# A four-layer cross-attention and expert network on one Trainium2 core: VectorE's update of a batch in three slots, and a mask as bias of the exponential

### What is the reference?

```python
x = x + _L0_xattn_ref(_layernorm(x), ctx_1024, ctx_1024, mask_Bx1xSxS2_bk1, ...)
x = x + _L0_ffn_ref(_layernorm(x), ...)
x = x + _L1_xattn_ref(_layernorm(x), ctx_1024, mask_BxS2_ik0, ...)
x = x + _L1_ffn_ref(_layernorm(x), ...)
x = x + _L2_xattn_ref(ctx_1024, _layernorm(x), ctx_1024, mask_1x1xSxS2_bk0, ...)
...
# each of them: scores = q @ k.T / sqrt(8), masked to a large negative number,
# softmax over the 77 keys, times v; heads joined; the first and third also times Wo
```

### What was edited?

Three edits.

1. VectorE, all three attentions: `update` is cut in two, and `updated_stats` (statistics and aggregates) is made a function of its own. In a slot, the low parts (x, queries, values, last values) and `split_tops` come first; then statistics of an update made one slot earlier; then the update; then `norm`. In the second stage `norm` stays in slot 3, the update goes to slot 4, the statistics to slot 5. In the other two the update stays in slot 5, behind `values_in`, and the statistics go to slot 6.
2. The second stage's mask is no product any more: in `turned(u)` the key product starts the sum, and the exponential has a bias column `kbias[r, i, b]`, one value for a key of the piece.
3. These columns are made in the first expert stage, at step 48, by a fifth call of `turn_mask`: five products of 4 columns from the masks that were turned before, and one copy of 20 columns by ScalarE. They lie where the wide attention later keeps its sums.

```diff
-        xsum = sb("xsum", [P, XS])
-        xnm = sb("xnm", [P, XS])
-        xrd = sb("xrd", [P, XS])
+        xstat = sb("xstat", [P, 3 * XS])
+        xsum, xnm, xrd = [xstat[:, j * XS:(j + 1) * XS] for j in range(3)]
+        kbias = xstat[:, 0:NPC * B].rearrange("p (i b) -> p i b", b=B)
...
-            for b in range({F0: B, F1: 1, F2: 0}[f]):
+            for b in range({F0: B + 1, F1: 1, F2: 0}[f]):
                 place(f.turns, f.NK // 2 + 4 * b, ("k", b))
...
+                if b == B:
+                    a.activation(xstat[:, 0:NPC * B], src[:, 0:NPC * B], ACT.Copy).then_inc(mask_in, 1)
+                    return
...
-                    a.activation(pT[u % 4][r, :], bank(2 + u % 2)[r, :], ACT.Exp).then_inc(p_ready, 1)
+                    if l == 1:
+                        if u == 0:
+                            act.wait_ge(mask_in, masks_in(1, B))
+                        a.activation(pT[u % 4][r, :], bank(2 + u % 2)[r, :], ACT.Exp,
+                                     bias=kbias[r, i, u // UB:u // UB + 1]).then_inc(p_ready, 1)
+                    else:
+                        a.activation(pT[u % 4][r, :], bank(2 + u % 2)[r, :], ACT.Exp).then_inc(p_ready, 1)
...
                     v.tensor_tensor(xb, xb, y.rearrange("p (t d) -> p t d", d=D), ALU.add).then_inc(x_upd, 1)
+
+                def updated_stats(b):
                     dve.wait_ge(x_upd, B * l + b + 1)
...
                     for what, b in APLAN[l].get(n - 1, []):
-                        if what == "B":
-                            norm(b)
-                            if l == 1 and b % NP:
-                                update(b // NP)
-                        elif what == "j":
-                            update(b)
-                        elif what == "x":
+                        if what == "x":
                             x_low(f.index, b, bank(6))
...
+                    for what, b in APLAN[l].get(n - 3, []):
+                        if what == "B" and l == 1 and b % NP:
+                            updated_stats(b // NP)
+                    for what, b in APLAN[l].get(n - 2, []):
+                        if what == "B" and l == 1 and b % NP:
+                            update(b // NP)
+                        elif what == "j":
+                            updated_stats(b)
+                    for what, b in APLAN[l].get(n - 1, []):
+                        if what == "B":
+                            norm(b)
+                        elif what == "j":
+                            update(b)
...
             def turn_mask(l, b, dst):
+                if b == B:
+                    pe.wait_ge(mask_in, masks_in(1, B - 1))
+                    for i, (start, w) in enumerate(PIECES):
+                        at = start % KC
+                        ins = mm(dst[0:w, i * B:(i + 1) * B], spreadb[:, at:at + w], maskT[:, :, 0], start=True, stop=True)
+                    ins.then_inc(mask_ps, 1)
+                    return
...
-                    mm(dst, spreadb[:, at:at + w], maskT[:, mask_slot(l, b), :], start=True, stop=False)
+                    bare = l == 1
+                    if not bare:
+                        mm(dst, spreadb[:, at:at + w], maskT[:, mask_slot(l, b), :], start=True, stop=False)
```

More of the change, by code:

```diff
@@ L495, in build @@
                     13: ("cols", 0), 15: ("x", 3)}, LEFT, LEFT]
-        MASKS = [0, B, 2 * B]
+        MASKS = [0, B, 2 * B + 1]
         def masks_in(l, b):
@@ L1785, in attention @@
                                         ).then_inc(med_lo, 1)
-                return update, norm
+                return update, updated_stats, norm
             def feed(f, tail):
@@ L1834, in feed @@
                     for what, b in f.head.get(k, []):
-                        update, norm = tail
+                        update, updated_stats, norm = tail
                         if what == "B":
@@ L1839, in feed @@
                                 update(B - 1)
+                                updated_stats(B - 1)
                         elif what == "j":
                             update(b)
+                            updated_stats(b)
                     for what, b in f.head.get(k - 1, []):
@@ L2197, in turned @@
                     q = [qst(l, b)[:, 2 * p + j, :] for j in range(2)]
-                    mm(dst, spreadb[:, at:at + w], maskT[:, mask_slot(l, b), :], start=True, stop=False)
+                    bare = l == 1
+                    if not bare:
+                        mm(dst, spreadb[:, at:at + w], maskT[:, mask_slot(l, b), :], start=True, stop=False)
                     if i == 2:
-                        mm(dst, kst[:, b, p, GW - GAP:GW + GAP], q[0], start=False, stop=False)
+                        mm(dst, kst[:, b, p, GW - GAP:GW + GAP], q[0], start=bare, stop=False)
                         ins = mm(dst, kst[:, b, p, GW:GW + 2 * GAP], q[1], start=False, stop=True)
                     else:
-                        ins = mm(dst, key_piece(b, p, i), q[i // 3], start=False, stop=True)
+                        ins = mm(dst, key_piece(b, p, i), q[i // 3], start=bare, stop=True)
                     ins.then_inc(t_ready, 1)
```

### What did one profiled run look like?

How to read it: one execution, slowest core, us unless ns; L and a number is a source line. 1 busy time by engine, 2 the same in 40 slices (tenths; PEclk the granted TensorE clock), 3 DMA queues, 4 the chain that set the end, 5 groups by cost and what they waited for, 6 DMA issues and landing times.

```text
span 1605.7 us, 22012 instructions
## 1 busy us (share of the span) xinstructions
PE 1407.7 (88%) x7236; PEld 1113.6 (69%) x7236; DVE 1029.3 (64%) x2075; ACT 847.1 (53%) x1607; POOL 543.5 (34%) x880
## 2 busy tenths in 40 slices
PE   3899799799999999988899998779999989875992
PEld 3655567555788888755578886568878878765992
DVE  4445578744666666755467776567776877745773
ACT  1244566335555555433577775456655656533661
POOL 7632511512332233341212102242323343332674
PEclk7699899799999999989999999789999999986996
DMA  6130232120913333311033000120000000033963
GB/s 151 32 91 2 60 112 92 40 61 19 251 40 106 131 118 109 109 40 60 11 70 119 29 25 1 50 108 1 1 5 12 1 15 1 20 153 100 382 255 86
DMA packets 67791, 123.14 MB, mean 77 GB/s; under 512 B 10200, under 2 KB 43792, under 8 KB 66399
## 3 DMA queue, kind: packets, MB, share of 16 engines
q1 hardware_dynamic: 40495, 104.57, 19.7%
q10 hardware_dynamic: 24688, 12.70, 3.0%
q0 software_dynamic: 2496, 4.47, 0.8%
HBM read 82.61 MB, written 29.16 MB: 70 GB/s over the span
## 4 chain that ended last, share of the span: by engine, by line
PE 67%; DVE 12%; POOL 8%; issue 8%; DMA 2%; ACT 2%; ACTq 0%; POOLq 0%; SPq 0%; DVEq 0%
PE psum L1983 11%; PE psum L1985 11%; PE psum L1984 11%; PE psum L2219 5%; PE psum L2359 4%; PE psum L2360 4%; PE psum L2361 4%; PE psum L2454 3%; PE psum L2174 2%; PE psum L2175 2%; POOL y_dram L994 2%; PE psum L2198 1%; POOL slots_dram L963 1%; PE psum L2203 1%; PE psum L2008 1%
## 5 line engine op out<-in xcount | busy, mean ns | idle before, releaser
L1798 DVE TENSOR_TENSOR hhl<-psum,hhl 128x512 fp32r<-128x512 f32 x336 | 230.3, 686 | 85.0 <-ACT hhl L1273 82.9
L1273 ACT ACTIVATE hhl<-psum 128x512 fp32r<-128x512 f32 x336 | 199.4, 594 | 3.4 <-DVE psum L1794 3.2
L1983 PE MATMUL psum<-xh,wl 128*128 128x512 f32 x464 | 190.2, 410 | 3.2 <-DVE hhl L1798 2.5
L1984 PE MATMUL psum<-xl,wh 128*128 128x512 f32 x464 | 185.4, 400 | 0.0
L1985 PE MATMUL psum<-xh,wh 128*128 128x512 f32 x464 | 184.7, 398 | 0.0
L1062 POOL TENSOR_SCALAR shared<-shared,xrd 128x589 f32<-128x589 f32 x128 | 97.4, 762 | 234.7 <-DVE xrd L1886 234.3
L1263 ACT ACTIVATE psum<-psum 128x512 f32<-128x512 f32 x208 | 120.9, 582 | 72.3 <-PE psum L1985 71.0
L1345 ACT ACTIVATE hhl<-psum 128x512 fp32r<-128x512 f32 (+1 forms) x160 | 95.3, 596 | 117.6 <-PE psum L2454 116.3
L1685 DVE TENSOR_REDUCE topneg<-psum 128x8 f32<-128x616 f32 x96 | 76.3, 797 | 118.1 <-PE psum L2175 117.6
L2359 PE MATMUL psum<-hhl,wl 128*128 128x512 f32 x336 | 135.5, 403 | 12.8 <-DVE xn L1818 9.4
L1794 DVE TENSOR_TENSOR psum<-act_out,psum 128x512 f32<-128x512 f32 x128 | 89.0, 695 | 85.6 <-PE psum L1985 79.9
(11 more groups left out here) (399 smaller groups left out, 3659.1 us busy)
## 6 DMA issues: line engine op xcount, KB each, us to landing
w3late<-w_dram SPq DMA_DIRECT2D x24, 768.0 KB
abkb<-w_dram SPq DMA_DIRECT2D x18, 768.0 KB
w_dram<-shared SPq DMA_DIRECT2D x16, 768.0 KB, 5.8
shared<-comb_dram SPq DMA_DIRECT2D x10, 1024.0 KB, 4.6
slots_dram<-late ACTq DMA_DIRECT2D x1, 9792.0 KB, 36.7
shared<-comb_dram SPq DMA_DIRECT2D x24, 256.0 KB
late<-in_f_dram SPq DMA_DIRECT2D x8, 768.0 KB, 5.5
shared<-in_f_dram SPq DMA_DIRECT2D x8, 768.0 KB, 7.4
```

What stands on the lines that cost most here:

```text
L1273: a.activation(hh[k % 4], h_bank(f, k), ACT.Copy).then_inc(f.hh_done, 1)
L1798: v.tensor_tensor(hl[k % 4], h_bank(f, k), hh[k % 4].bitcast(f32), ALU.subtract).then_inc(f.h_ready, 1)
L1983: mm(dst, ll, rh, start=start, stop=False)
L1984: mm(dst, lh, rl, start=False, stop=False)
```

### How fast was the old version?

| | us |
|---|---|
| median of 3 runs | 1604.9 |
| lowest, highest | 1604.57, 1605.0 |
| the profiled execution | 1607.48 |
| its span | 1605.7 |
| PE busy | 1407.7 (88%) |
| DVE busy | 1029.3 (64%) |
| ACT busy | 847.1 (53%) |
| POOL busy | 543.5 (34%) |

### Faster or slower?

The kernel now needs 1.1% less time.

The kernel with the change took 1586.5 us, the median of 4 runs (1582.94 to 1593.55), against 1604.74 before (4 runs): ratio 0.989, 95% interval 0.9868 to 0.9911. The forecast was 1587.0, range 1581 to 1596. The profiled execution took 1584.89 us, span 1581.8. Two more measurements of the same kernel, on other chips, gave ratios of 0.9885 and 0.9856, 20.7 and 25.2 us under the kernel before beside them.

A forecast was written before the change was run, and what follows sets the result against it. TensorE, busy 87.5 of 92 us in the second attention, was taken as the bound, its waits lost in full. 7.5 + 1.9 + 4.3 + 5.0 - 0.3 = 18.4 us off, plus 0.6 for a low stretch: 1587.0 us, range 1581 to 1596.

The forecast's parts named there:

- Part 1: First and third attentions, slot 5: four TensorE waits for the last values fall from 2.13 to 0.25 us, 7.5 us gained.
- the slower rival: Later statistics delay normalisation; six transposes of batches 0 and 1 wait on GpSimd, low clock follows: 1608.7 us, chance 0.03.
- Part 2: Second attention, slot 4: update no longer ahead of the queries, 1.15 us in batch 1 and 0.75 in batch 2, 1.9 gained.
- Part 3: Low-clock stretches behind three of the six shortened waits go, one in the second attention: 4.3 us, 0 as other end.
- Part 4: Second attention: forty mask products go, less costs on ScalarE, GpSimd and weight loads: 5.0 us gained (0 to 9.2).
- The 0.4 for weight loads: Second attention: some nine slots lose about 0.05 us each, as L2203's 0.19 us load outlasts an L2175 of 0.14.
- the 0.6 that I added: Added to the forecast time: half of a low-clock stretch that the new 1.2 us wait on GpSimd may bring.
- Part 5: First expert stage: five added products of 4 columns and a 20-column copy cost 0.3 us (0 to 1.15).
- the clock is not regained: Rival: the grant stays low behind the shortened waits, 4.3 us are lost: 1591 us (1589 to 1593), chance 0.18.
- the mask was hidden: Rival, second attention: the 40 products only fill waits; 1592 us, 1596 with the clock lost too; chance 0.12 for both.
- another task still stands before L1669: Rival: the reordering on VectorE does not take effect, so parts 1 to 3 are lost: 1600 us, chance 0.03.
- the signs of being wrong: Slots of 1.89 us stay, transposes of batches 0 and 1 wait on GpSimd, or low-clock stretches keep their number elsewhere.

The follow-up runs named there:

- the kernel with one slot: Against the changed kernel: in the first and third attentions VectorE does a batch's update and statistics together in one slot; 1589.42 us, against 1584.4.
- the kernel with both masks: Against the changed kernel: the second attention keeps its mask products beside the exponential's bias, so the mask is added twice; 1590.37 us, against 1584.4.

### Why was the prediction right, and where it was not?

**Part 1** (7.5 us): right to 0.1. Four waits fell from 2.14 to 0.25. The statistics in slot 6 hold up nobody, and no transpose of batch 0 or 1 waits longer for GpSimd (the waits of the first and third attention, 2.0 and 1.5 us in batch 2, stood before as well), so the slower rival is out; the kernel with one slot shows the delay that it was made of.

**Part 2** (1.9): right. Alone the wait fell to 0.24 as forecast; with the mask gone too it is 0.45, the growth that part 4 counted as 0 for these slots.

**Part 3** (4.3): right where it looked, and far too narrow. Stretch by stretch, what stands behind the waits that went is the forecast: in the first attention two waits of 1.9 and then 1.7 us of clock (forecast 1.6), in the second 3.1 for parts 2 and 3 (3.0), in the third two waits of 1.9 and 1.7 (1.6). But I looked for the clock only there. The other 1.6 us of the first attention's 7.1 stand behind the untouched wait for GpSimd, and the kernel with the mask as bias alone, which changes nothing in that attention, has them too; the end of the third gives 1.6 back. For the change the table has -1.6 or -1.7 before 316 us, -1.5 behind the second attention and -2.5 to -5.1 behind 800 us, where matmuls take 0.39 us instead of 0.63 and nothing else differs. The last goes with the order of the third attention: every kernel that has it there gains 2.5 to 5.1 us behind 800, those without it 0.3 to 1.8. How much the clock gives in all can be estimated in two ways. The 26 to 29 us less at the low level, at half the speed, are 13 to 15 us. And of the 25.0 to 27.6 us that the table has from 80 us on, the waits (9.4) and the products (4.2) leave 11.4 to 14.0. Either way it is near half of the gain, where the forecast had 4.3 of 18.4.

**Part 4** (5.0): 4.2. The exponentials and the products, in the view of lines (min/median/max ns, times, forms):

```profile
L1196 ACT ACTIVATE shared<-psum,xstat x40: 676/687/698, 309.8 to 383.3; 128x512 f32<-128x512 f32 x32, 104x512 f32<-104x512 f32 x8
```

- The slots of 1.74 and 1.09 us came as forecast. But slot 7 of each batch (1.79 to 1.64) is held by VectorE's loop as well and gives 0.15, where I had counted 0.23, as do two or three others: 0.4 to 0.5 less.
- The 0.4 for weight loads did not appear: 1/8 gives 0.22, 1/2 and 1/3 0.21 and 0.20. At most 0.03 a slot in places where I had 0.05. Keeping the row made the sum worse, though the row itself stands (loads of 128 fp32 columns take 0.19 to 0.20 us after the change as well): what was wrong is that such a load must lengthen the slot. The rule of the Trainium skill, page "TensorE: Matmul & The Clock Gate", section "LDWEIGHTS (loading the stationary operand)", an estimate of 107 ns for such a load, would have given the better sum from a duration that the trace does not have.
- ScalarE: 0.687 us per exponential, 0.4 to 0.5 us on the path (forecast 0.75). The Trainium skill, "ScalarE: Activation LUTs", section "What ACT_TABLE_LOAD costs", says that a pointer operand adds some 93 ns; 687 against 597 agrees.
- GpSimd's wait: 1.18, forecast 1.2; slot 3/8 is 1.04 longer. No low clock followed in these traces, so the 0.6 that I added was not needed.
- Slot 0/2 is 0.7 longer with the change (3.18 for 2.45), by the clock.

**Part 5** (0.3): the five products are one group of 0.31 us. The stretch that holds them is not longer:

```profile
253.25 0.31 PE L2098 MATMUL psum<-late 77*128 77x4 bf16 x5
```

**The sum.** Attentions: forecast 18.7, measured 19.3 to 19.7 by the table, 18.3 to 18.4 with the cut at 803. Outside, the unforecast gain of 5.7 to 8.3 us met a start that was 1.1 to 2.0 us later up to 80 us and, in half of the runs, a lower clock: of the four runs of after, the two longest have a grant of 0.935 and 0.932 where the other two have 0.940. That the median came within 0.5 us of the forecast is partly luck: the two later measurements gain 3 and 7 us more than forecast, each against before beside it.

Of the other rivals, "the clock is not regained" and "the mask was hidden" fall by the table and by the kernel with both masks, and "another task still stands before L1669" by the timeline. Of the signs of being wrong none came: the slots of 1.89 us are 1.74, and the low-clock stretches did not keep their number (from 75 us on 23 in before, 17, 16 and 16 in the change).

### What carries over to other kernels?

A step that nobody needs soon goes behind the steps for which the next engine stands still, and cut in pieces no longer than the slack of a slot; that part could be forecast to 0.1 us from one trace here. Count for each slot what ends its loop before giving it the full price of a removed product, and when a matmul goes, look at what now waits one slot further on. Low-clock stretches were worth as much as the waits and products themselves, and a term for them should take in all of the program behind the change, untouched waits included, and reach to both sides; to tell a gain of 2 us here, compare lengths of stretches between two traces and not the medians alone.

### What did the runs show of the hardware?

- Two parts of a change that shorten waits in the same place are not additive through the clock: 2.9 and 3.1 us alone, 7.4 together; after a wait of 1.80 us the grant was 0.66 over 10 us, after 0.45 it was full.
- The same program with the same wait (2.14, 2.16) ran at 0.63 us a pass once and at 0.39 once.
- Behind three untouched waits (2.0, 2.5 and 1.95 us) the grant was 0.50, 0.50 and 1.00 in before and 1.00, 1.00 and 0.50 in the change.
- The first mask landed so that TensorE began at 18.0 to 25.1 us, over fourteen traces of kernels with the same start: more scatter than the effect of most of the edits here.
- Over 23 runs of before the time varied by 5.8 us (1602.39 to 1608.15).

The best version is the change with the transposes of batch 2 one slot later: 1577.92 and 1580.09 us, ratios 0.9834 (0.9813 to 0.9855) and 0.9832 (0.9816 to 0.9847). It beats before clearly. Against the change it was 2.5 us better beside it, with overlapping runs, and 1.6 to 1.8 us better in the second attention of each of three traces. Later transposes in the second attention alone (1581.18) can't be told from it.

What stays open: what exactly sets the grant, so that near half of the gain is measured and not explained; why the change's three starts were all late; and why the one-slot kernel has its low clock sooner in the third attention.
